# Head 0 of a fused attention and int8 layer: order of the first loads, and the waits of TensorE on them

### What is the reference?

```python
q1, k1, q2, k2, v = (heads(x @ w.T) for w in (q1_w, k1_w, q2_w, k2_w, v_w))   # 16 heads of 128
attn1 = softmax(q1 @ k1.T / sqrt(128)); attn2 = softmax(q2 @ k2.T / sqrt(128))
x = layernorm(x + heads_joined((attn1 - lam * attn2) @ v) @ o_w.T)
q, s = per_token_int8(x)
x = layernorm(x + float16((q @ weight.T) * s * w_scale + bias))
```

### What does the change do?

GpSimd issues the second weight load of head 0 ahead of the second load of `xT`, so the wait for the first weight load now stands between the first and the second load of `xT`. TensorE no longer waits for everything before head 0: it waits for the first weight load, then before each of the 256 matmuls of head 0's v projection for the load of `xT` that holds that matmul's chunk; behind the v projection it waits for the second weight load and for the loads of `xT`. No matmul, and not their order, is changed.

```diff
                 g.dma_start(out=wq_sb[:, 0:4096], in_=wqkv_d[0, :, 0:4096]).then_inc(sWQ, 16)
                 g.dma_start(out=xtv[:, 0:4, :], in_=xdv[:, 0:4, :]).then_inc(sXT, 16)
-                g.dma_start(out=xtv[:, 4:8, :], in_=xdv[:, 4:8, :]).then_inc(sXT2, 16)
                 g.wait_ge(sWQ, 16)
                 g.dma_start(out=wq_sb[:, 4096:10240], in_=wqkv_d[0, :, 4096:10240]).then_inc(sWQ, 16)
+                g.dma_start(out=xtv[:, 4:8, :], in_=xdv[:, 4:8, :]).then_inc(sXT2, 16)
                 g.dma_start(out=xtv[:, 8:12, :], in_=xdv[:, 8:12, :]).then_inc(sXT3, 16)
                 g.dma_start(out=xtv[:, 12:16, :], in_=xdv[:, 12:16, :]).then_inc(sXT4, 16)
...
             def _(te):
-                for _s in (sXT, sXT2, sXT3, sXT4):
-                    te.wait_ge(_s, 16)
                 for h in range(H):
-                    te.wait_ge(sWQ, 16 * (h + 2))
+                    te.wait_ge(sWQ, 16 if h == 0 else 16 * (h + 2))
...
                         for c in range(NC_):
+                            if h == 0:
+                                te.wait_ge((sXT, sXT2, sXT3, sXT4)[c // 4], 16)
                             mm = te.matmul(
...
                         mm.then_inc(sPM, 1)
                         g += 1
+                    if h == 0:
+                        te.wait_ge(sWQ, 32)
+                        for _s in (sXT2, sXT3, sXT4):
+                            te.wait_ge(_s, 16)
                     for m, _dst in enumerate((q1_sb, k1_sb, q2_sb, k2_sb)):
```

### Where does the old version spend its time?

One profiled execution on the slowest core, in us unless ns is written; L12 is line 12 of the kernel. 1 busy time (PEld: TensorE's weight loads), 2 busy tenths in 40 slices (PEclk: granted clock), 3 DMA queues, 4 the chain that ended last, 5 costly groups with the idle time before them and its releaser, 6 DMA issues.

```text
span 3192.5 us, 44993 instructions; the slowest of 8 cores (3185.6 to 3192.5 us)
## 1 busy us (share of the span) xinstructions
PE 2937.9 (92%) x16640; PEld 1447.6 (45%) x16640; DVE 1289.7 (40%) x1585; ACT 1270.6 (40%) x1347; POOL 44.7 (1%) x85
## 2 busy tenths in 40 slices
PE   0999999999999999999999999999999998886997
PEld 0445454545454545454545454545454543343443
DVE  0123333343434343434343434242424247776676
ACT  0171717171717171717171717171717172332232
POOL 0000000000000000000000000000000000000000
PEclk9999999999999999999999999999999999898998
DMA  9665111101011101010101010101000132436233
GB/s 159 150 185 153 24 18 23 21 21 21 20 21 20 22 19 22 20 25 16 26 16 25 16 26 15 26 15 29 12 3 6 49 104 87 122 106 203 88 112 119
DMA packets 93426, 172.77 MB, mean 54 GB/s; under 512 B 68160, under 2 KB 68160, under 8 KB 86688
## 3 DMA queue, kind: packets, MB, share of 16 engines
q0 software_dynamic: 14016, 86.38, 13.6%
q1 hardware_dynamic: 79200, 83.51, 8.2%
HBM read 174.07 MB, written 50.33 MB: 70 GB/s over the span
## 4 chain that ended last, share of the span: by engine, by line
PE 87%; DVE 5%; ACT 2%; another core or an unknown queue 2%; issue 2%; DMA 1%; DVEq 0%; ACTq 0%; SPq 0%
PE psB L236 14%; PE psA L236 14%; PE psA L253 7%; PE psB L253 7%; PE pO L272 7%; PE pO L273 7%; PE pS L274 7%; PE pS L275 6%; PE psA L224 4%; PE psB L224 4%; PE pffnA L705 3%; PE pffnB L705 3%; ACT pb L302 2%; PE pattnL L499 2%
## 5 line engine op out<-in xcount | busy, mean ns | idle before, releaser
L302 ACT ACTIVATE pb<-psA 128x1024 bf16<-128x1024 f32 x512 | 524.7, 1025 | 1152.3 <-PE psA L253 1152.3
L302 ACT ACTIVATE pb<-psB 128x1024 bf16<-128x1024 f32 x512 | 524.9, 1025 | 123.3 <-PE psB L253 123.3
L236 PE MATMUL psB<-xTb,wq 128*128 128x512 bf16 x2048 | 462.9, 379 | 0.0
L236 PE MATMUL psA<-xTb,wq 128*128 128x512 bf16 x2048 | 462.9, 379 | 0.0
L43 DVE RECIPROCAL r<-sc_ 128x512 f32<-128x512 f32 x128 | 429.2, 3353 | 13.9 <-DVE r L43 0.5
L43 DVE COPY sc_<-pS 128x512 f32<-128x512 f32 x128 | 88.5, 692 | 774.1 <-PE pS L280 767.6
L253 PE MATMUL psA<-q,k 128*128 128x512 bf16 x1024 | 304.4, 379 | 81.4 <-ACT pb L302 80.8
L273 PE MATMUL pO<-pb,v 128*128 128x512 bf16 x960 | 364.3, 379 | 0.0
L274 PE MATMUL pS<-pb,ones 128*128 128x512 bf16 x960 | 364.3, 379 | 0.0
L275 PE MATMUL pS<-pb,ones 128*128 128x512 bf16 x960 | 364.1, 379 | 0.0
L272 PE MATMUL pO<-pb,vv 128*128 128x512 bf16 x960 | 364.1, 379 | 0.0
(11 more groups left out here) (96 smaller groups left out, 2160.0 us busy)
## 6 DMA issues: line engine op xcount, KB each, us to landing
wq<-wqkv POOLq DMA_DIRECT2D x15, 2560.0 KB, 19.0
xin<-x SPq DMA_DIRECT2D x16, 1024.0 KB, 7.4
out<-oo SPq DMA_DIRECT2D x16, 1024.0 KB, 4.8
xTb<-xT POOLq DMA_DIRECT2D x4, 2048.0 KB, 40.0
stg<-wo POOLq DMA_DIRECT2D x16, 512.0 KB, 6.5
wob<-stg SPq DMA_DIRECT2D x16, 512.0 KB, 2.7
stg<-wffn POOLq DMA_DIRECT2D x16, 512.0 KB, 4.3
wfb<-stg SPq DMA_DIRECT2D x16, 512.0 KB, 2.7
```

Source lines behind the costliest of these rows:

```text
L236: mm = te.matmul(projb[g % 2][:, 0:512], wslice(m + 1, c), xT_sb[:, c * S + qt * 512: c * S + qt * 512 + 512], start=(c == 0), stop=(c == ...
L302: sc.activation(pb_sb[:, (s % 3) * 1024:(s % 3) * 1024 + 1024], sbank[c % 2][:], AF.Exp, scale=INV_SQRT_HD,).then_inc(sEXP, 1)
```

### What were the times without the change?

| what | us |
|---|---|
| time, median of 2 runs (3192.83 to 3194.41) | 3193.62 |
| profiled execution, its own time | 3194.06 |
| its span on the slowest core (all cores: 3185.6 to 3192.5) | 3192.5 |
| TensorE busy with matmuls in it | 2937.9 (92%) |
| TensorE idle before the first matmul | 73.15 |

### Faster or slower?

Slower: a run takes 0.58% more time than it did.

| what | before | after |
|---|---|---|
| time, median, us | 3194.23 | 3212.98 |
| ratio after / before, 95% interval | | 1.0058 [1.0045, 1.0070] |
| profiled execution, its own time, us | 3194.06 | 3210.91 |
| its span on the slowest core, us | 3192.5 | 3209.4 |

The change makes the kernel slower by about 0.6%, 18 us, and the time lies outside the forecast range of 3189 to 3204 us. In some executions, of either kernel, the cores of a die show a lower granted clock and take longer; the medians are over all executions, the ratios leave such executions out.

A forecast was written before the change was run, and what follows sets the result against it. TensorE was taken to bound nearly the whole kernel, after a transfer-bound idle start of 73.15 us. A 0.7 us gain against 2.4 us of waits made 1 to 2 us more: 3195 us, no change, range 3189 to 3204.

The forecast's parts named there:

- the loads: Start of the kernel: reordering removes no byte, so the last load of xT should land near 73 us again.
- The second weights: Second weight load of head 0: lands about 13 us earlier, one 2048 KB load at 156 GB/s.
- the weights of head 1: Loads at the start: issued earlier, but still served behind xT.
- there is little to hide: Head 0's v projection: just 12 matmuls of the first tile can run ahead of the last load; 244 stay behind.
- The size of the gain: Matmuls run ahead in head 0's first token tile: worth 12/16 of a tile's 0.89 us, 0.7 us.
- the price of a met wait: Head 0's v projection: if a wait isn't quite hidden, 10 ns each give 2.4 us over 244 matmuls.
- strongest way to a slower end: Head 0's v projection: each met wait costs its matmul again, doubling 15 tiles of 0.89 us, 13 us, to 3207 us.

### Why was the prediction wrong?

**The main cause.** The change put 256 waits before matmuls of 128 columns, and a met wait, one whose semaphore reached its value long ago, still takes time in TensorE's line of instructions. With one wait before each matmul of head 0's v projection a tile of 16 takes 2.2 us, 138 ns a matmul, where it took 0.89 us, 56 ns, without. The waits alone, added to the kernel before with nothing else changed, gave 3212.35 us (ratio 1.0062), as the whole change does (3212.98, 1.0058); the changed kernel with the waits left only in the first of 16 tiles gave 3190.9 (0.9994). Over the 15 tiles behind the first the loss is 33.18 - 15 x 0.89 = 19.8 us. Against it stand 4.1 us that only the kernel before lost in this stretch (2.8 us in its first tiles of 1.86, 1.71, 1.71 and 1.05 us, three of them at about half the later pace, and 1.3 us in and behind a gap whose cause stays open) and 0.25 us of the first tile, now partly done ahead; a gap of 0.65 us ahead of q1 comes on top. That leaves 16.1 us, and with 0.6 us in the first q1 tile and a start 0.16 us later it is the 16.9 us between the two spans.

**Right: the loads.** The forecast said that reordering loads without removing a byte leaves the last load of `xT` where it was: it landed at 73.3 us (73.15 before). The second weights came 12.2 us earlier (13 forecast), and the weights of head 1, issued earlier, were served behind `xT` and landed at 88.7 (88.2).

**Right: there is little to hide.** Since a tile sums over all 16 chunks and the tiles go one after another, only 12 matmuls could run ahead of the last load, and only 12 did. With the loss taken away the kernel was not measurably faster (0.9994 [0.9983, 1.0005]). The size of the gain, 0.7 us, was put too low: it took 0.89 us for the first tile, which took 1.86 us in the kernel before, so that 12 of its 16 matmuls were worth 1.4 us.

**Wrong: the price of a met wait.** The step that failed was "if a wait isn't quite hidden, 10 ns each give 2.4 us". No row stood behind those 10 ns. The waits cost 82 ns each (138 - 56), eight times as much. The rows of before could not give the price: there a wait stands before 16 matmuls or before four or two of 512 columns, and at such distances it is free. That does not say what it costs before every matmul of 128 columns. The forecast's own strongest way to a slower end, "each met wait costs as much again as its matmul", was the right mechanism and still too small: a wait cost 1.5 times its matmul (82 against 56 ns), and the kernel took 3213 us in place of 3207. The forecast range, which ended at 3204 us, left even the 3207 out.

**What sets the price.** With one wait before each 128-column matmul a stretch from wait to wait takes 139 ns, with one before each second 145 ns; the array alone would need 56 and 112. With one before each fourth (225 against 223 ns) or before each matmul of 512 columns (216 against 216) nothing is lost. A second wait adds 108 ns. So the loss is what is left of about 140 ns after the array time of the matmuls between two waits. It reads as a line of instructions that is worked off beside the array: as long as it is ahead, its time is hidden. The lead can be seen being used up where such waits were put into a later head, which follows directly on 512-column matmuls that gave the line time: the second tile starts 1.50 us behind the first, and the third 2.16 us behind the second. A limit on the number of instructions does not fit: a wait and two matmuls take only 6 ns more than a wait and one.

The Trainium skill, "Perfetto Trace Analysis", section "Sequencer-only Instruction (DRAIN, etc)", describes such a form for instructions that the sequencer handles alone: it goes through the wait itself, and only then fetches the next instruction. The 108 ns that a second wait adds fit it, but no run here shows the sequencer at work. The Trainium skill, "Advanced Engine Details and Errata", section "Network/Comms", gives 50 to 100 ns for reading a semaphore value from the sequencer; whether that is what the wait spends is not shown here, and the measured 108 ns lie just above it.

**Not the clock.** Without these waits a tile follows the clock: with the waits left only in the first tile, it took 1.05 us on a core with a granted clock of 0.81 and 0.89 us on one at 1.00. With a wait before each matmul it does not: in the changed kernel a tile took 2.21 us on core 2 at a granted clock of 0.50, the lower level (1.2 GHz), and 2.21 us on core 4 at 1.00, the higher one (2.4 GHz), both from about 94 to 96 us. The clock adds 0.5 us on core 0, in the first tile of q1 behind the projection (4.08 us at a granted clock of 0.83, against 3.61 on core 4 at 1.00).

### What carries over to other kernels?

In these runs a wait on TensorE was free only where the matmuls between it and the next wait kept the array busy for longer than the about 140 ns that a wait and its matmuls take in the line of instructions: two matmuls of 128 columns were too few, four of them or one of 512 columns were enough. So put a wait once where its load is first needed and not in the inner loop: a semaphore that only rises need not be asked again for the other 15 tiles. And before starting early on a part of the data, see how much of the work can end with that part; where each tile sums over all of it, only the first tile can begin.

### What did the runs show of the hardware that was not expected?

- A met wait is not seen in any row shown or named here: neither the instruction nor an idle time stands there, TensorE stands as 99% busy in the stretch (19.82 of the 20 us from 80 to 100), and just the pace of the matmuls, 138 ns instead of 56, tells of it.
- The clock fell in the stretch with two waits before each matmul: with one matmul every 247 ns the granted clock was 0.55 over the stretch, so that TensorE was mostly at the lower of its two levels (1.2 GHz), and the first tile of q1 behind it took 5.78 us by its length (3.62 is usual). With one matmul every 139 ns it was 0.90. Neither pace moved with it.
- The granted clock does not show the slow start: in the kernel before the second and third tile took 107 ns a matmul (1.71 us / 16), about twice the later 56 ns, while the granted clock of that stretch (73.15 to 78.42 us) reads 1.00.
- A second wait right behind a wait adds 108 ns, while a second matmul behind a wait adds only 6 ns (145 - 139): what a matmul takes of its own in the line seems mostly hidden. That is not shown, and which part of the 108 ns is fetching and which is the wait itself stays open.
